# Two graph-attention layers: layer 0's leaky ReLU moved from DVE to ACT and POOL, with a new stage order

**Trace summary.** How to read it: one execution, slowest core, us unless ns; L and a number is a source line. 1 busy time by engine, 2 the same in 40 slices (tenths; PEclk the granted TensorE clock), 3 DMA queues, 4 the chain that set the end, 5 groups by cost and what they waited for, 6 DMA issues and landing times. The chain is left out here.

```text
span 4086.2 us, 84900 instructions
## 1 busy us (share of the span) xinstructions
PE 3839.6 (94%) x27912; PEld 3071.5 (75%) x27912; DVE 3355.3 (82%) x7552; ACT 2451.9 (60%) x6403; POOL 849.7 (21%) x776
## 2 busy tenths in 40 slices
PE   4799999999999999999999999999999999999997
PEld 2577777777777777777777777777777777777775
DVE  1688888888888888888888888888888888888884
ACT  2465665665665665665665665665665665665662
POOL 0022122122122122222122122122122122122121
PEclk7899999999999999999999999999999999999999
DMA  3323322322322322322332232232232233233220
GB/s 104 81 67 78 85 69 77 84 70 76 83 72 75 81 75 74 78 79 74 77 80 74 74 83 75 72 82 77 71 82 78 70 82 79 69 82 80 68 68 24
DMA packets 260640, 309.45 MB, mean 76 GB/s; under 512 B 58368, under 2 KB 161792, under 8 KB 260608
## 3 DMA queue, kind: packets, MB, share of 16 engines
q1 hardware_dynamic: 257936, 309.03, 29.4%
q10 hardware_dynamic: 2672, 0.01, 0.0%
HBM read 90.71 MB, written 16.78 MB: 26 GB/s over the span
## 5 line engine op out<-in xcount | busy, mean ns | idle before, releaser
L657 DVE TENSOR_TENSOR A<-T,M 128x2048 f32<-128x2048 f32 x512 | 1170.6, 2286 | 289.7 <-PE O L717 193.1
L780 PE MATMUL T<-ident,P 128*128 128x128 f32 x4096 | 630.7, 277 | 114.5 <-ACT PT L457 76.5
L448 ACT ACTIVATE P<-P 128x256 f32<-128x256 f32 x1024 | 512.7, 503 | 376.0 <-DVE P L603 376.0
L780 PEld LDWEIGHTS T<-ident,P 128*128 128x128 f32 x4096 | 482.4, 142 | 227.5 <-ACT P L448 95.3
L717 PE MATMUL G<-at,w_sb 128*128 128x256 f32 x2048 | 494.4, 384 | 5.4 <-ACT gT L520 4.3
L717 PE MATMUL O<-A,V 128*32 128x256 f32 x8192 | 493.9, 382 | 0.7 <-DVE A L657 0.7
L717 PE MATMUL G<-w_sb,gT 128*128 128x256 f32 x2048 | 483.7, 379 | 0.9 <-ACT gT L520 0.9
L356 POOL TENSOR_TENSOR rs_b<-ve_b,minus_half 128x2 f32<-128x2 f32 x128 | 89.6, 700 | 1877.8 <-DVE ve_b L545 1877.8
L595 DVE CUSTOM_DVE_ANT_0 P<-S,negm 128x256 f32<-128x256 f32 x1024 | 392.6, 421 | 88.3 <-issue 87.6
L717 PE MATMUL S<-Ks,Qs 96*128 96x256 f32 x1536 | 391.8, 337 | 69.3 <-DVE P L595 41.9
L717 PEld LDWEIGHTS G<-at,w_sb 128*128 128x128 f32 x2048 | 385.4, 191 | 84.2 <-issue 25.9
(11 more groups left out here) (99 smaller groups left out, 6321.1 us busy)
## 6 DMA issues: line engine op xcount, KB each, us to landing
Ks<-kh SPq DMA_DIRECT2D x1024, 64.0 KB, 2.0
Qs<-qh SPq DMA_DIRECT2D x1024, 64.0 KB, 2.0
Ks<-kl SPq DMA_DIRECT2D x512, 64.0 KB, 2.0
Qs<-ql SPq DMA_DIRECT2D x512, 64.0 KB, 2.0
xT<-in_xT SPq DMA_DIRECT2D x64, 256.0 KB, 3.3
adj_in<-in_adj SPq DMA_DIRECT2D x64, 256.0 KB, 3.6
x_in<-in_x SPq DMA_DIRECT2D x64, 256.0 KB, 2.9
xTf<-in_xT SPq DMA_DIRECT2D x64, 256.0 KB, 4.4
```

The source lines that it names most:

```text
L448: last = nc.scalar.activation(pb[:, k, 0:N], pb[:, k, 0:N], ACT.Exp, bias=pb[:, k, N:N + 1], scale=-1.0, accum_out=sum0[:, t, h:h + 1])
L657: nc.vector.tensor_tensor(A1[:, :, q:q + 2, t, :], probs, mask, ALU.mult).then_inc(A1_ready, 1)
L780: last = nc.tensor.transpose(bank_[:, at:at + P], probs[:, k, P * j:P * j + P], ident[:, :])
```

**Old kernel.**

- median of 3 runs: 4084.56 us (4083.68 to 4085.99)
- profiled execution: 4088.35 us, span 4086.2 us
- mean granted TensorE clock: 0.988 of full
- busy: TensorE: 3839.6 us (94%)
- busy: DVE: 3355.3 us (82%)
- busy: ACT: 2451.9 us (60%)
- busy: POOL: 849.7 us (21%)

**Computes.**

```python
# layer 0, per graph, 8 heads of 32 channels
e = einsum('whqd,whkd->whqk', q, k)
e = where(e >= 0, e, 0.2 * e)                       # the leaky ReLU
attn = softmax(where(adj > 0, e, -9e15))
h = layernorm(attn @ v)
out = layernorm(concat([h, features]) @ Wffn.T) + features
# layer 1: scores, softmax, then four masked products with four value matrices
attn = softmax(q @ k.T / sqrt(32))
out = sum_r (attn * (adj == r)) @ v_r
x = layernorm(src + out @ Wo + bo)
x = layernorm(x + gelu(x @ W1 + b1) @ W2 + b2)
```

**Patch.** The leaky ReLU of the negated score x is min(x, 0.2 x) = x - Relu(0.8 x). DVE did it in one instruction on 128x514 elements. Now ACT writes neg0 = Relu(0.8 P0) from SBUF to SBUF and POOL subtracts it from P0, both placed in stage R0.u. The new tile neg0 takes the room of x_in (x is loaded straight to xb, and the bias added in place) and of zf0 (now the same memory as oT0, so the oT0 copy waits for the previous graph's last use). The order of the stages is another one.

```diff
-S0.7/1 Z1/3 load_xT/0 v1.0/2 T0.6/1 T0.7/1 load_adj/0 W1/3 load_xTf/1 m1/2 S1.0/2 r1/3 A0.1/1 v1.1/2 o0/1 h1/2
-O0/1 v1.2/2 S1.1/2 v1.3/2 v0/0 N0/1 X1/3 T1.0/2 S1.2/2 S1.3/2 b1/2 L0.0/1 T1.1/2 L0.1/1 F0/1 F1.0/3 T1.2/2 k0/0
-Y0/1 F1.1/3 S1.4/2 T1.3/2 m0/0 q0/0 F1.2/3 S1.5/2 S1.6/2 T1.4/2 A1.0.0/2 A1.0.1/2 A1.0.2/2 A1.0.3/2 F1.3/3
-S1.7/2 R0.0/0 T1.5/2 S0.0/0 R0.1/0 F2.0/3 T1.6/2 F2.1/3 T0.0/0 S0.1/0 R0.2/0 h0/0 S0.2/0 F2.2/3 T1.7/2 R0.3/0
-T0.1/0 F2.3/3 load_adjT/1 T0.2/0 x1/1 A1.1.0/2 S0.3/0 R0.4/0 S0.4/0 r2/3 q1/1 R0.5/0 k1/1 T0.3/0 A1.1.1/2
-load_x/0 A1.1.2/2 S0.5/0 R0.6/0 T0.4/0 V1/2 A0.0/0 S0.6/0 Y1/3 e0/0 A1.1.3/2 R0.7/0 T0.5/0
+v1.0/2 Z1/3 A0.0/1 T0.4/1 W1/3 S0.5/1 m1/2 R0.6/1 v1.1/2 T0.5/1 R0.7/1 r1/3 S0.6/1 load_adjT/1 v1.2/2 S0.7/1
+h1/2 v1.3/2 T0.6/1 S1.0/2 T0.7/1 X1/3 S1.1/2 T1.0/2 A0.1/1 o0/1 S1.2/2 load_x/1 F1.0/3 O0/1 T1.1/2 load_xT/0
+e0/1 load_adj/0 v0/0 F1.1/3 N0/1 S1.3/2 T1.2/2 b1/2 F1.2/3 S1.4/2 L0.0/1 S1.5/2 T1.3/2 F0/1 L0.1/1 k0/0 F1.3/3
+Y0/1 A1.0.0/2 m0/0 A1.0.1/2 q0/0 S1.6/2 T1.4/2 A1.0.2/2 A1.0.3/2 F2.0/3 S1.7/2 T1.5/2 F2.1/3 R0.0/0 T1.6/2
+F2.2/3 S0.0/0 R0.1/0 T1.7/2 h0/0 F2.3/3 T0.0/0 S0.1/0 R0.2/0 x1/1 A1.1.0/2 A1.1.1/2 T0.1/0 r2/3 R0.3/0 S0.2/0
+Y1/3 k1/1 A1.1.2/2 load_xTf/0 A1.1.3/2 S0.3/0 V1/2 T0.2/0 R0.4/0 q1/1 T0.3/0 S0.4/0 R0.5/0
...
-        x_in = sb("x_in", [P, T, D])
...
+        neg0 = sb("neg0", [P, 2, 2, N + 1])
...
-        zf0 = sb("zf0", [P, C, N])
+        zf0 = oT0
...
             def load_x(n):
                 if later(n):
-                    sp.wait_ge(xb_ready, n)
-                sp.dma_start(x_in[:, :, :], graph(x_v, n)).then_inc(x_loaded, 16)
+                    sp.wait_ge(x1_ready, n)
+                sp.dma_start(xb[:, :, :], graph(x_v, n)).then_inc(x_loaded, 16)
...
+            def R0(n, u):          # POOL
+                pool.wait_ge(neg0_ready, n * U + u + 1)
+                nc.gpsimd.tensor_tensor(P0[:, u % 2, :, :], P0[:, u % 2, :, :], neg0[:, u % 2, :, :], ALU.subtract)\
+                    .then_inc(leaky0_ready, 1)
...
+            def R0(n, u):          # ACT
+                act.wait_ge(max0_ready, n * U + u + 1)
+                if u >= 2 or later(n):
+                    act.wait_ge(leaky0_ready, n * U + u - 1)
+                nc.scalar.activation(neg0[:, u % 2, :, :], P0[:, u % 2, :, :], ACT.Relu, scale=1.0 - SLOPE)\
+                    .then_inc(neg0_ready, 1)
...
             def o0(n):
                 act.wait_ge(av0_psum, n * C + C)
+                if later(n):
+                    act.wait_ge(ffn0_psum, n * T)
                 nc.scalar.copy(oT0[:, :, :], two(O0)).then_inc(oT0_ready, 1)
...
-            def S0_(n, u):         # DVE
-                dve.wait_ge(max0_ready, n * U + u + 1)
-                pb = P0[:, u % 2, :, :].rearrange("p k n -> p (k n)")
-                nc.vector.scalar_tensor_tensor(pb, pb, SLOPE, pb, ALU.mult, ALU.min).then_inc(leaky0_ready, 1)
```

More of the change, by code:

```diff
@@ L192, in graph_layers_kernel @@
         scores0, max0_ready = sem("scores0"), sem("max0_ready")
+        neg0_ready = sem("neg0_ready")
         leaky0_ready, exp0_ready = sem("leaky0_ready"), sem("exp0_ready")
@@ L359, in e0 @@
                 pool.wait_ge(x_loaded, 16 * (n + 1))
-                if later(n):
-                    pool.wait_ge(x1_ready, n)
-                nc.gpsimd.tensor_tensor(xb[:, :, :], x_in[:, :, :], vec("L0_gnn_b2"), ALU.add).then_inc(xb_ready, 1)
+                nc.gpsimd.tensor_tensor(xb[:, :, :], xb[:, :, :], vec("L0_gnn_b2"), ALU.add).then_inc(xb_ready, 1)
+            def R0(n, u):
+                pool.wait_ge(neg0_ready, n * U + u + 1)
+                nc.gpsimd.tensor_tensor(P0[:, u % 2, :, :], P0[:, u % 2, :, :], neg0[:, u % 2, :, :], ALU.subtract)\
+                    .then_inc(leaky0_ready, 1)
             def O0_(n):
@@ L408, in Y1 @@
                     .then_inc(out_ready, 1)
-            all_graphs({"e0": e0, "O0": O0_, "F0": F0, "Y0": Y0, "b1": b1, "r1": r1_, "X1": X1, "r2": r2_, "Y1": Y1},
+            all_graphs({"e0": e0, "R0": R0, "O0": O0_, "F0": F0, "Y0": Y0, "b1": b1, "r1": r1_, "X1": X1, "r2": r2_, "Y1": Y1},
                        pool.Fori)
@@ L522, in F1 @@
                 last.then_inc(gT_ready, 1)
-            all_graphs({"q0": q0, "k0": k0, "v0": v0, "S0": S0_, "T0": T0_, "o0": o0,
+            all_graphs({"q0": q0, "k0": k0, "v0": v0, "R0": R0, "S0": S0_, "T0": T0_, "o0": o0,
                         "N0": N0, "x1": x1_, "q1": q1, "k1": k1, "S1": S1_, "V1": V1_, "X1": X1, "F1": F1}, act.Fori)
@@ L695, in Y1 @@
                 normalise("b1", n, r2, r2, n2_ready)
-            all_graphs({"m0": m0, "q0": q0, "k0": k0, "R0": R0, "S0": S0_, "O0": O0_, "N0": N0,
+            all_graphs({"m0": m0, "q0": q0, "k0": k0, "R0": R0, "O0": O0_, "N0": N0,
                         "F0": F0,
```

**Forecast.** TensorE was taken to bound the steady part; the new order's waits, 4.6 us a graph against 2.2, partly hidden, were taken as about +1.7 us a graph, +105 us: 4190 us, range 4040 to 4260.

**Outcome.** The edit cost 4.4% of the run time.

The changed kernel takes 4262.72 us (median; 4262.04 to 4263.54) against 4085.27 us: ratio 1.0437, interval 1.0422 to 1.0453, 178 us slower. The prediction was 4190 us, range 4040 to 4260.

The account below looks back on a forecast made before the run.

Parts of the forecast that it names:

- TensorE bounds the steady part, and all its waits together are 2.2 us a graph: TensorE busy 615.7 of 638 us, idle 22.3; removing every wait would save 2.2 us a graph, some 135 us.
- Few waits from the longer chain between scores and exponential: Scores to exponential gets roughly 1.2 us longer per step; 5 to 8 us of other matmuls cover most chains.
- The order brings 4.6 us of wait a graph against 2.2: TensorE's waits from the new stage order: together 4.6 us a graph against 2.2, up to +2.4 us x 62 = +150 us.
- The transpose directly behind A0.1: o0 must wait for the oT0 copy, queued on ACT behind other copies, activations and exponentials: about 1.9 us of wait.
- T0.7 and T1.0: Transposes before o0 in the new order: some 0.8 us of wait.
- The three transposes between mask multiplies: T1.5, T1.6, T1.7 stand about 2.6 us of TensorE work apart, the mask multiply takes 2.29 us: about 1.4 us wait.
- F1.1: Follows F1.0 after T1.1 and v0, while the GELU stands behind two exponentials and a table load: about 0.5 us.
- The change adds nothing to TensorE: The change gives TensorE no added work; the new steps go to ACT and POOL, and DVE loses 5.8 us a graph.
- Some of this will hide behind itself: Of the up to +2.4 us a graph of added waits, only about +1.7 us was taken, +105 us in all.
- The other way: DVE, freed of 5.8 us a graph, finishes earlier; old waits vanish, 1.2 us left: about 4025 us; faster given 0.23.

**Why the prediction had the direction right and the size too small.**

The main cause of the slowdown is the new order of the stages, not the leaky ReLU on its new engines: with the leaky ReLU left out altogether, the kernel took 4061.1 us in the old order and 4230.0 us in the new one, 169 of the 178 us. The six kernels side by side (us):

| leaky ReLU | old order | new order |
|---|---|---|
| left out | 4061.1 | 4230.0 |
| one step on DVE, in stage S0.u | 4084.8 | 4505.8 |
| ACT and POOL, in stage R0.u | 4866.4 | 4262.7 |

The 178 us are then 169 for the order, plus 33 for the new steps in the new order (4262.7 - 4230.0, with whatever giving up the two tiles costs), less the 24 that the DVE step had cost in the old one. But the order has no price of its own: it costs 169 us with no leaky ReLU, costs 421 with the DVE step, and wins 604 with the new steps. The seven waits of TensorE in the changed kernel are, within 0.1 us, those of the new order with no leaky ReLU, which is why the split with 169 is the one to go by.

- **TensorE bounds the steady part, and all its waits together are 2.2 us a graph: right.** TensorE was busy 615.7 of 638 us. In the old order, leaving the leaky ReLU out won 24 us (ratio 0.9947), so taking 5.8 us a graph off DVE could win no more than that there. DVE's 82% was no sign of a limit.
- **Few waits from the longer chain between scores and exponential: right for the new order.** The new steps take 0.63 us (ACT) and 1.28 us (POOL), and the wait at the last transpose of the probabilities is 0.61 to 0.62 us, against 0.53 with no leaky ReLU. In the old order the same steps take the kernel to 4866.4 us. The longest wait there comes through POOL's queue: the last subtraction stands behind a bias add that waits for its load, and TensorE waits 5.92 us at one transpose. With that bias add moved behind it, the kernel took 4638.7 us. The Trainium skill, "PSUM — Partial Sum Buffer", section "Engine vs sequencer instructions", says that the queues of ScalarE, VectorE and GpSimdE are strictly first in, first out; the trace agrees (subtraction at 1985.19, directly behind the add that was held up until 1983.76).
- **The 33 us of the new steps come from a place that was not foreseen.** Compared start by start, a graph of the changed kernel and one of the new order with no leaky ReLU differ in one place by more than 0.1 us: the last transpose, score step and value product around the turn of the list (T0.3, R0.5, v1.0) lose 0.15 + 0.24 + 0.09 = 0.48 us, some 30 us in 62 graphs. Just ahead of them DVE makes a copy (r <- rinv) whose mean is 1413 ns, against 768 with no leaky ReLU, while an output step runs on POOL, behind a subtraction. No run takes this part by itself.
- **The order brings 4.6 us of wait a graph against 2.2: near in the sum, not in the parts.** TensorE's idle time is 41.1 of 638 us, that is 4.1 us in a graph of 64.3 us. The transpose directly behind A0.1 waited 0.88 us for the oT0 copy, not 1.9. The exponentials of S1.0 had ended at 1939.24 when T1.0 began at 1939.59, so T1.0 did not wait at all, and ACT began the copy at 1941.43, only 0.24 us after A0.1's end (1940.12 + 1.07). T0.7, the last transposes of layer 0's probabilities, and X1, the transposes of a normalised sum of layer 1, waited 0.62 and 0.28 us (0.8 forecast, at T0.7 and T1.0). The three transposes between mask multiplies waited 0.35, 0.50 and 0.51 us (1.4 forecast). F1.1, the second group of matmuls that the GELU works on, started 0.26 us late by the spacing of starts (0.5 forecast), though the profile lists no wait there; its weight load waited 0.49 us for the GELU's output. N0, the transposes of the normalised h0, waited 0.67 us, which was not foreseen. That wait follows the normalise of h0 on DVE, which took 1.60 us for its two instructions while POOL ran two adds. Its mean is 841 ns an instruction, 843 in the new order with no leaky ReLU, and 407 before, so the order causes it and not the new steps.
- **"The change adds nothing to TensorE": this is the step that failed.** The sum took a wait for its idle time and put TensorE's busy time at unchanged. The matmuls stayed the same (27912, at full clock), but the busy time rose by 52 us, beside 123 us more of idle time (105 forecast); that is 0.8 and 2.0 us a graph, together the 2.8 us by which a graph got longer (64.3 - 61.5). With each wait TensorE also loses the overlap of one group with the next. By the spacing of starts, less that of the same group where nothing is waited for, the seven waits shown as 3.8 us come to about 5.0 us, and the three of before, shown as 2.0, to about 2.6 (an estimate from one graph of each trace). The rest of the 0.8 us lies in delays with hardly any idle time, like those at F1.1 and around R0.5.
- **"Some of this will hide behind itself": right in kind, too large in size.** The forecast took 1.7 us a graph for the added waits, out of 2.4 us. The idle time rose by 2.0 us, so this step makes some 18 of the 73 us by which 4190 us was too low; most of the others are the busy time.
- **The other way, that DVE, freed, finishes earlier and the waits vanish: this did not come about.** With the mask multiplies of three units halved on top of the change, TensorE's waits behind them vanished and one of 2.06 us appeared before the third score step of layer 0, for the last of 18 copies that stack the operands. The kernel took 4298.5 us. From the query product of layer 0 (q0) to that score step the old order takes 16.75 us with 16.00 us of TensorE work in it, and the new order 16.19 us with 14.69 us. The length is near the same, and the new list has 1.3 us less work to fill it with.

What stays open: how the 169 us divide among the single waits. Moving o0 and N0 later (4727.4 us) and issuing half of the copies of Ks0 earlier (4342.7 us; 4306.9 us with the halved multiplies) each made a new and longer wait elsewhere, so none of the three measured the wait that it was meant to remove.

**What to carry to other kernels.**

When every engine walks through one list, each stage moved drags its part on every other engine along. So a list is judged by the stretches of the limiting engine between a producer and its consumer: where the work there is shorter than the way from one to the other, time is lost. A wait is counted by how late the next start is, and not by the idle time shown. Before an instruction is taken off a busy engine, leave it out and time that: here the answer, 24 us, was the most to be won in the old order, and the new order that houses the replacement cost 169. A step put on a lightly loaded engine (POOL at 21%) takes that engine's queue onto the critical path; look at what stands in front of it, loads above all.

**What the runs showed of the hardware.**

- A wait of TensorE costs more than its own length when the clock falls behind it. After waiting 5.92 us, eight matmuls took 3.61 us instead of 1.89, the lower of the two levels (1.2 instead of 2.4 GHz), with a granted clock of 0.61 on average over the 6 us around them. With one wait of 2.0 to 2.1 us in each graph, and TensorE otherwise nearly full, the clock stayed full behind two waits and fell behind the third, again and again: the granted clock averaged 0.81 over 6 us, and that graph took 65.9 us where the others took 64.3. The kernel's mean clock was 0.934 in the run of 4866 us against 0.988 before. The Trainium skill, "TensorE: Matmul & The Clock Gate", section "What's actually happening", names the two levels; the 3.61 and 1.89 us agree.
- Some instructions of DVE that work in SBUF stretch when POOL runs beside them: the normalise of h0 went from a mean of 407 to 841 ns an instruction, the masks (128x512, int32 to bf16) from 419 to 607 ns, the copy r <- rinv (128x512) from 426 to 1413 ns. The mask multiply, which reads one operand from PSUM, kept its 2286 ns in both kernels. The Trainium skill, "SBUF — State Buffer", section "Who interferes with whom", says that DVE and GpSimd share a port pair, that a DVE instruction in a 2-port mode contends with GpSimd for it, one of them holding it for a whole instruction, and that one with at most one input in SBUF, outside these modes, does not contend. These rows agree; in which mode an instruction ran, none of them shows.
